# Graph attention layers: mask added ahead of the leaky step, own sums as a column of the value product, relu in an evacuation, loops written out

## What was changed

In layers 1 and 3 VectorE adds the mask to the row sums straight from PSUM, with the running maximum (the mask is -2^100). ScalarE then adds the own sum as a bias and applies the leaky step (Prelu) from SBUF; the maximum goes through the same two steps as a 128x4 tile before it is negated. The own sums come out of the value product as its 129th column. The relu moves from the normalising to the evacuation of the transposed batch, the normalising is shared by VectorE and ScalarE, the values are evacuated on ScalarE instead of VectorE, all four tiles are divided on GpSimd, now in stage b3, and the update of x goes to GpSimd. Layer 3's ELU moves from b3 to b4. `over_steps`, which all four layers call, writes all 20 steps out. The setup also writes the weights with the own column into one tile.

The diff, with declarations, setup and what is only renamed, moved or removed in whole functions left out:

```diff
-RAMP = 6
...
 def over_steps(eng, step):
-    for t in range(RAMP):
-        step(*stages(t // 2, t % 2))
-    with eng.Fori(RAMP // 2, BATCH // 2) as pair:
-        for par in range(2):
-            step(*stages(pair, par))
-    for t in range(BATCH, BATCH + LAGS - 1):
+    for t in range(BATCH + LAGS - 1):
         step(*stages(t // 2, t % 2))
...
+            def scale_values(b):
+                there, used = held(pool, b.n + 1), held(pool, b.n - 1)
+                pool.wait_ge(s["rtotal_ready"], 1)
+                pool.wait_ge(s["rtotal_ready"], there)
+                if last_layer:
+                    pool.wait_ge(s["wh_ready"], there)
+                    if due(used):
+                        pool.wait_ge(s["pv_done"], used)
+                for t in range(TILES):
+                    if last_layer:
+                        out_, in_ = whs[:, b.par, t, :], wh[:, b.par, t, 0:DIM]
+                    else:
+                        out_ = in_ = prob[:, b.par, t, :]
+                    nc.gpsimd.tensor_scalar(out_, in_, rtotal[:, b.par, t:t + 1], 1.0, ALU.mult,
+                                            ALU.mult).then_inc(s["prob_ready"], 1)
+            def update(b):
+                pool.wait_ge(s["elu_ready"], b.n + 1)
+                nc.gpsimd.tensor_tensor(x_rows(X, b), x_rows(X, b), elu[:], ALU.add).then_inc(s["x_updated"], 1)
             def step(b0, b1, b2, b3, b4):
-                if b2:
-                    pool.wait_ge(s["masked"], b2.n + 1)
-                    pool.wait_ge(s["erow_ready"], b2.n + 1)
-                    for t in range(TILES):
-                        if due(4 * b2.n + t - 3):
-                            pool.wait_ge(s["score_ready"], 4 * b2.n + t - 3)
-                        nc.gpsimd.tensor_tensor(base[:, t, :], away[:, b2.par, t * NODES:(t + 1) * NODES],
-                                                e_row[:, b2.par, :], ALU.add).then_inc(s["base_ready"], 1)
-                if b0:
-                    norm.on_pool(nc, pool, b0, s["h_ready"], b0.n - 1)
                 if b0 and not last_layer:
                     if due(b0.n - 1):
                         pool.wait_ge(s["masked"], b0.n - 1)
                     pool.dma_start(adj[:, b0.par, :].rearrange("p (t m) -> p t m", m=NODES),
                                    adj_in[bass.ds(b0.n, 1), :, :].rearrange("b (t p) m -> p (b t) m", p=P)
                                    ).then_inc(adj_got[b0.par], 16)
-                if b2:
...
+                if b3:
+                    scale_values(b3)
+                if b0:
+                    norm.on_pool(nc, pool, b0, (s["xn_dve"], s["xn_act"]), b0.n - 1)
+                if b4:
+                    update(b4)
             over_steps(pool, step)
...
             def masked_scores(b, t):
                 u = 4 * b.n + t
-                there, read = held(dve, u + 1), held(dve, u - 3)
-                dve.wait_ge(s["rise_ready"], 1)
-                dve.wait_ge(s["rise_ready"], there)
-                dve.wait_ge(s["base_ready"], there)
+                if t == 0:
+                    there = held(dve, b.n + 1)
+                    dve.wait_ge(s["erow_psum"], 1)
+                    dve.wait_ge(s["erow_psum"], there)
+                    dve.wait_ge(s["masked"], there)
+                read = held(dve, u - 3)
                 if due(read):
-                    dve.wait_ge(s["exp_ready"], read)
-                nc.vector.tensor_tensor_reduce(score[:, t, :], rise[:, t, :], base[:, t, :], 1.0, -FAR,
-                                               ALU.add, ALU.max, top[:, t:t + 1]).then_inc(s["score_ready"], 1)
-                dve.wait_ge(s["score_ready"], u + 1)
-                nc.vector.tensor_scalar(ntop[:, t:t + 1], top[:, t:t + 1], -1.0, None,
-                                        ALU.mult).then_inc(s["ntop_ready"], 1)
+                    dve.wait_ge(s["leaky_ready"], 1)
+                    dve.wait_ge(s["leaky_ready"], read)
+                nc.vector.tensor_tensor_reduce(score[:, t, :], psR[:, b.par, :],
+                                               away[:, b.par, t * NODES:(t + 1) * NODES], 1.0, -FAR,
+                                               ALU.add, ALU.max, top[:, b.par, t:t + 1]).then_inc(s["score_ready"], 1)
+            def maxima(b):
+                dve.wait_ge(s["score_ready"], 4 * b.n + 4)
+                dve.wait_ge(s["wh_ready"], b.n + 1)
+                if due(b.n):
+                    dve.wait_ge(s["peak_ready"], b.n)
+                nc.vector.tensor_tensor(summit[:], top[:, b.par, :], e_own[:, b.par, :], ALU.add
+                                        ).then_inc(s["summit_ready"], 1)
+            def negated(b):
+                dve.wait_ge(s["peak_ready"], b.n + 1)
+                if due(4 * (b.n - 1)):
+                    dve.wait_ge(s["exp_ready"], 4 * (b.n - 1))
+                nc.vector.tensor_scalar(ntop[:, b.par, :], peak[:], -1.0, None, ALU.mult
+                                        ).then_inc(s["ntop_ready"], 1)
...
...
+            def reciprocals(b):
+                dve.wait_ge(s["exp_ready"], 4 * b.n + 4)
+                nc.vector.reciprocal(rtotal[:, b.par, :], total[:, b.par, :]).then_inc(s["rtotal_ready"], 1)
+            def negatives(b):
                 dve.wait_ge(s["pv_done"], b.n + 1)
                 if due(b.n):
                     dve.wait_ge(s["expneg_ready"], b.n)
                 nc.vector.tensor_scalar(neg[:], psO[:], 0.0, None, ALU.min).then_inc(s["neg_ready"], 1)
+            def elus(b):
+                dve.wait_ge(s["expneg_ready"], b.n + 1)
                 if due(b.n):
                     dve.wait_ge(s["x_updated"], b.n)
-                nc.vector.scalar_tensor_tensor(out=pos[:], in0=psO[:], scalar=0.0, in1=x_rows(X, b),
-                                               op0=ALU.max, op1=ALU.add).then_inc(s["pos_ready"], 1)
+                nc.vector.scalar_tensor_tensor(out=elu[:], in0=expneg[:], scalar=-1.0, in1=psO[:],
+                                               op0=ALU.add, op1=ALU.max).then_inc(s["elu_ready"], 1)
+            def normalise(b):
+                if due(b.n - 1):
+                    dve.wait_ge(s["hT_psum"], b.n - 1)
+                norm.apply_on_dve(nc, dve, xn[:, b.par, :], x_tiles(X, b), b, range(TILES // 2)
+                                  ).then_inc(s["xn_dve"], 1)
...
             def step(b0, b1, b2, b3, b4):
+                if b3:
+                    reciprocals(b3)
+                if b2:
+                    masked_scores(b2, 0)
+                if b4:
+                    negatives(b4)
+                if b2:
+                    masked_scores(b2, 1)
+                    masked_scores(b2, 2)
+                    masked_scores(b2, 3)
+                    maxima(b2)
+                if b4:
+                    elus(b4)
+                if b3 and not last_layer:
+                    evacuate(b3, 1)
+                if b2:
+                    negated(b2)
                 if b0:
                     norm.on_dve(nc, dve, x_tiles(X, b0), b0)
-                if b2 and not last_layer:
-                    copy_values(b2)
-                if b2:
-                    masked_scores(b2, 0)
-                if b3 and not last_layer:
-                    evacuate(b3, 1)
-                if b2:
-                    masked_scores(b2, 1)
-                if b4 and not last_layer:
-                    elu_parts(b4)
-                if b2:
-                    masked_scores(b2, 2)
+                if b1:
+                    mask(b1)
                 if b3 and not last_layer:
                     evacuate(b3, 3)
-                if b2:
-                    masked_scores(b2, 3)
-                if b4 and not last_layer:
-                    update(b4)
-                if b3 and last_layer:
-                    elu_parts(b3)
-                if b1:
-                    dve.wait_ge(s["eown_psum"], b1.n + 1)
-                    if due(4 * (b1.n - 1)):
-                        dve.wait_ge(s["rise_ready"], 4 * (b1.n - 1))
-                    nc.vector.tensor_scalar(e_own[:, b1.par, :], psE[:, 0:TILES], 1.0 - SLOPE, None,
-                                            ALU.mult).then_inc(s["eown_ready"], 1)
-                if b2:
-                    dve.wait_ge(s["exp_ready"], 4 * b2.n + 4)
-                    nc.vector.reciprocal(rtotal[:, b2.par, :], total[:, b2.par, :]).then_inc(s["rtotal_ready"], 1)
-                if b2 and not last_layer:
-                    dve.wait_ge(s["rtotal_ready"], b2.n + 1)
-                    for t in range(TILES // 2):
-                        pr = prob[:, b2.par, t, :]
-                        nc.vector.tensor_scalar(pr, pr, rtotal[:, b2.par, t:t + 1], None,
-                                                ALU.mult).then_inc(s["prob_dve"], 1)
-                if b1:
...
-                if b1 and last_layer:
-                    copy_values(b1)
-                if b3 and last_layer:
-                    update(b3)
+                if b0:
```

(197 more changed lines are left out.)

94 lines of the change are left out of this document (29 added, 65 removed).

## The program it belongs to

```python
Wh = jnp.einsum('bni,io->bno', h, W)
e1 = Wh @ a1
e2 = Wh @ a2
e = e1[:, :, None] + e2[:, None, :]
e = jnp.where(e > 0, e, ALPHA * e)            # ALPHA = 0.2
scores = jnp.where(adj > 0, e, neg)
attention = jax.nn.softmax(scores, axis=2)    # layer 3: axis=1
h_prime = jnp.einsum('bnm,bmo->bno', attention, Wh)
return jax.nn.elu(h_prime)
```

## Baseline

| what | before |
|---|---|
| time, median of 3 | 1224.46 us (1222.31 to 1228.61) |
| span of the profiled execution | 1226.0 us |
| busy share of the span: PE, DVE, ACT, POOL | 78%, 80%, 67%, 69% |
| busy in 497 to 612 us (layer 1), of 115 us: PE, DVE, ACT, POOL | 95.1, 101.2, 87.5, 97.0 us |
| busy in 1060 to 1200 us (layer 3), of 140 us: PE, DVE, ACT, POOL | 107.5, 120.3, 110.3, 121.5 us |
| exponential of a 128x512 tile, ACT, mean | 720 ns |
| copy of a 128x512 tile from PSUM, DVE, mean | 684 ns |
| granted TensorE clock, share of full, in those two stretches | 0.84, 0.87 |

### One profiled run, no edit

The page is one execution under the profiler, slowest core; times in us unless marked ns, Lnnn a source line. Parts: engine busy times, 40 slices in busy tenths (PEclk is TensorE's granted clock), DMA queues, the critical chain, the costliest instruction groups (busy, mean ns, idle before and its releaser), DMA issues. The chain is left out here.

```text
span 1226.0 us, 24969 instructions
## 1 busy us (share of the span) xinstructions
PE 950.7 (78%) x6310; PEld 750.5 (61%) x6340; DVE 977.0 (80%) x2696; ACT 817.5 (67%) x1779; POOL 841.5 (69%) x1060
## 2 busy tenths in 40 slices
PE   3588888778788884688888489889898986687775
PEld 1365555555555552576777466767676775577664
DVE  2678888888888873889898489897988784888885
ACT  1587777777777782687877376556666642877883
POOL 1357677766666685878888388776666752888884
PEclk9999999989989996788889789999999997888888
DMA  6544444334334202232322122112121200000000
GB/s 147 111 96 89 89 90 92 83 78 93 85 87 89 64 11 35 35 53 34 51 34 35 22 31 35 22 32 33 18 34 17 34 1 1 9 27 26 26 26 26
DMA packets 61457, 61.43 MB, mean 50 GB/s; under 512 B 7632, under 2 KB 48720, under 8 KB 61264
## 3 DMA queue, kind: packets, MB, share of 16 engines
q0 software_dynamic: 25344, 25.17, 13.9%
q1 hardware_dynamic: 36048, 35.52, 11.2%
HBM read 56.46 MB, written 4.19 MB: 49 GB/s over the span
## 5 line engine op out<-in xcount | busy, mean ns | idle before, releaser
L257 POOL TENSOR_SCALAR att_prob<-att_prob,att_rtotal 128x512 f32<-128x512 f32 x256 | 173.7, 696 | 104.6 <-DVE att_rtotal L325 104.6
L418 ACT ACTIVATE att_prob<-att_score,att_low 128x512 f32<-128x512 f32 x256 | 184.0, 720 | 74.2 <-DVE att_low L310 73.3
L310 DVE CUSTOM_DVE_ANT_0 att_score<-att_psS,att_away 128x512 f32<-128x512 f32 x256 | 170.7, 684 | 40.0 <-PE att_psS L502 38.7
L680 POOL TENSOR_TENSOR gat_base<-gat_away,gat_e_row 128x512 f32<-128x512 bf16 x128 | 169.5, 1352 | 9.1 <-ACT gat_e_row L878 8.8
L515 PE MATMUL att_psT<-all_kept,att_prob 128*128 128x128 f32 x1024 | 150.0, 290 | 18.3 <-ACT att_probT L425 16.0
L1042 DVE COPY_PREDICATED kinds_chosen<-kinds_is_kind,kinds_psS 128x256 f32<-128x256 uint16 x384 | 135.4, 438 | 33.7 <-PE kinds_psS L1165 33.4
L515 PEld LDWEIGHTS att_psT<-all_kept,att_prob 128*128 128x128 f32 x1024 | 126.8, 150 | 53.0 <-issue 33.8
L719 DVE CUSTOM_DVE_ANT_0 gat_score<-gat_rise,gat_base 128x512 f32<-128x512 f32 x128 | 130.1, 1016 | 21.0 <-ACT gat_rise L818 9.8
L425 ACT ACTIVATE att_probT<-att_psT 128x512 f32<-128x512 f32 x192 | 111.2, 588 | 24.2 <-PE att_psO L529 13.7
L828 ACT ACTIVATE gat_prob<-gat_score,gat_ntop 128x512 f32<-128x512 f32 x128 | 92.0, 720 | 52.8 <-DVE gat_ntop L722 51.5
L1163 PE MATMUL kinds_psS<-kinds_hhi,kinds_ahi 128*128 128x512 f32 x256 | 118.4, 463 | 9.3 <-DVE kinds_not_first L1073 8.4
(11 more groups left out here) (131 smaller groups left out, 2404.3 us busy)
## 6 DMA issues: line engine op xcount, KB each, us to landing
att_adj<-in_adj POOLq DMA_DIRECT2D x16, 512.0 KB, 5.8
att_qs<-att_qhi SPq DMA_DIRECT2D x128, 64.0 KB, 2.0
att_ks<-att_khi SPq DMA_DIRECT2D x128, 64.0 KB, 2.0
gat_adj<-in_adj POOLq DMA_DIRECT2D x16, 512.0 KB, 5.8
kinds_adj<-in_adj POOLq DMA_DIRECT2D x16, 512.0 KB, 5.8
all_x<-in_x SPq DMA_DIRECT2D x16, 256.0 KB, 2.8
att_qs<-att_qlo SPq DMA_DIRECT2D x64, 64.0 KB, 2.0
att_ks<-att_klo SPq DMA_DIRECT2D x64, 64.0 KB, 2.0
```

Source lines behind the costliest of these rows:

```text
L257: nc.gpsimd.tensor_scalar(pr, pr, rtotal[:, nt, hd:hd + 1], 1.0, ALU.mult, ALU.mult).then_inc(s["prob_ready"], 1)
L310: nc.vector.tensor_tensor_reduce(score[:, hd, :], psS[:, hd, :], away[:, b.par, nt * NODES:(nt + 1) * NODES], 1.0, FAR, ALU.add, ALU.min, ...
L418: nc.scalar.activation(prob[:, nt, hd, :], score[:, hd, :], ACT.Exp, bias=low[:, hd:hd + 1], scale=-1.0, accum_out=total[:, nt, hd:hd + 1] ...
L680: nc.gpsimd.tensor_tensor(base[:, t, :], away[:, b2.par, t * NODES:(t + 1) * NODES], e_row[:, b2.par, :], ALU.add).then_inc(s["base_ready" ...
```

## Measured

The kernel now needs 4.4% more time.

The changed kernel takes 1280.42 us (median of 4 runs, 1276.2 to 1281.96), the kernel before 1226.53 us (median of 4, 1222.31 to 1229.11): ratio 1.0435, 95% interval 1.0406 to 1.0464. It is slower.

The account below looks back on a forecast made before the run. It took a chain through POOL and VectorE, no engine full, to bound both attention layers; -32 us (last layer), -5 (first), perhaps -3 (loops written out) and +3 (later end) gave 1187 us, range 1156 to 1217.

Parts of the forecast that it names:

- The loop of the first layer, 11.4 us a batch, -5 us: First graph attention layer: the chain from exponentials through projection, value copy and exponentials takes about 11.4 us against 11.7, -5 us.
- The time to compare with: First graph attention layer before the change: 11.7 us a batch, from one reciprocal to the next.
- The last layer, 9.0 us a batch, -32 us: Last graph attention layer: VectorE's round takes some 9.0 us, ScalarE about 8.5; 2 us less over 16 batches, -32 us.
- The stretched score: Before the change: the score reading POOL's base sum is stretched to 1.02 us, against 0.68 for the like operation from PSUM.
- The loops written out, -3 us: Layers 0 and 2: writing the loops out gives perhaps -3 us.
- The step later at the end, +3 us: Last layer: it now ends a step later, +3 us.
- The table loads, the named way to a slower kernel: Both attention layers: four ScalarE table loads a batch at 1.28 us, kernel about 1315 us; slower given 0.11.

## Afterwards

### Why the prediction was wrong

It forecast 1187 us, faster; the kernel took 1280 us, 4.35% slower than before. The main cause is one wait in the first graph attention layer: ScalarE's copy of the projected values, which the change put ahead of the exponentials, must wait until the product of the same step has read the old content of its buffer, and this ties the whole product into the loop of a batch. The copy sat idle 7.0 us in each batch, and a batch went from 12.3 to 16.9 us, 67 us over the layer. With a third buffer for the values alone the kernel took 1205 us, and with the copy moved behind the exponentials alone 1199 us; the kernel before took 1224 us beside them.

- **The loop of the first layer, 11.4 us a batch, -5 us.** The prediction added up exponentials, reciprocal, scores, ELU, one evacuation, last transpose, projection, value copy, exponentials. This step failed: it let the value copy start when the projection ended. In the diff, copy_values also waits for pv_done of b.n - 1, which in batch t-1 is the product of batch t-3, issued behind the projection in the same step. The rest of the sum was right: with the third buffer, which removes that wait, a batch took 11.6 us, its three parts (to the end of the evacuation, to the end of the projection, copy and exponentials) took 4.8, 2.5 and 3.7 us in one of the shorter batches, where 5, 2.9 and 3.5 were forecast, and the layer's stretch became 7.3 us shorter than before (224.1 to 216.8). Before the change the copy had a like wait, but on VectorE at the top of the next step; there it idled VectorE 6.0 us in all from 530 to 640 us, never over 1.6 at a time.
- **The time to compare with.** The prediction took 11.7 us for a batch before the change; that was one interval, and the mean of fourteen was 12.3. Without the wait the gain was thus 0.6 to 0.7 us a batch (11.6 over nine batches, 11.7 over thirteen), not 0.3.
- **TensorE's clock was left out.** TensorE idled 4.4 us in every batch of the lengthened loop, and the granted clock of the layer lay at 0.69 of 2.4 GHz, part of the time on the 1.2 GHz level; the projection of the values took 1.93 us. With filling matmuls in the idle time, the wait kept, the clock was 0.97, the projection took 1.05 us, and a batch 15.8 us instead of 16.9. So the clock alone gave back 1.1 us, net of the filling; with the wait removed by a third buffer it came back by itself, to 0.94, and the batch fell to 11.6.
- **The last layer, 9.0 us a batch, -32 us.** Right in direction, mis-sized: the part behind the first scaled values became 15.1 us shorter, where -32 and the +3 for the later end were forecast. A batch took 9.8 us, not 9.0, against 11.0; the forecast was VectorE's round alone. VectorE's normalising took 1.45 us, because its first operation runs beside GpSimd's update of x; with the update moved away it took 0.60 us, and a batch 9.6 us. For the remaining 0.6 us the timeline points to ScalarE's leaky steps, which that round does not count; no run isolated this.
- **The stretched score.** The prediction put the score's 1.02 us down to GpSimd's base sums beside it. It fell to 0.68 us, but the change also moved an input to PSUM. The trace of the kernel before parts the two: with both inputs in SBUF the score took 1.43 us beside base sums and 0.69 us for the last tile of the same batch, when they had ended. Right.

```profile
1133.75 0.69 DVE L719 CUSTOM_DVE_ANT_0 gat_score<-gat_rise,gat_base 128x512 f32<-128x512 f32 x1
```

- **The loops written out, -3 us.** Layer 2 with the lead of layer 3 became 2.9 us shorter. From its first normalised tile to layer 3's first statistics it took 330.2 us before and 327.2 to 329.2 in the five traces with the loops written out. Layer 0's 0.8 us is less than the 2.9 by which these five differ there. So 1 to 3 us of layer 2 fit the term; no run isolated it.
- **The step later at the end, +3 us.** From the last reciprocal to the end it took 1226.0 - 1212.4 = 13.6 us before and 1274.4 - 1256.9 = 17.5 us after, +3.9: about right.
- **The table loads, the named way to a slower kernel.** The prediction feared that ScalarE would load tables each time that the leaky step and the exponential take turns. That did not come: three loads in the whole kernel before and after, and the leaky step (712 ns) costs what the exponential does (710 ns). The kernel ended on the slower side by another way, which the prediction did not have.

### What to carry to other kernels

When work moves to another place in an engine's order, list every semaphore it waits for, the ones that free its buffer too, and ask what stands behind it in that order: here a wait for a buffer cost little behind the critical operations and closed a loop in front of them. The sign of it in this trace was a long idle time of every engine once per round, with lower busy shares than before; one more buffer, or a later place, opened the loop. Take a period from many rounds, not from one.

### What the runs showed of the hardware

GpSimd's addition of two SBUF tiles slowed some single-input VectorE operations beside it, small ones too. A normalising operation of 128x128 took 0.34 us alone, and two took 1.45 us together where the first ran beside the 1.26 us update; moving the update away brought the two to 0.60 us. The negation of a 128x4 tile went from 0.17 to 0.57 us when the update was moved beside it, and ended when the update ended (1158.68 and 1158.65 us). It is not so for every operation: in the kernel before, all 128 negations of a 128x1 tile took 0.15 us, also the one that ran wholly beside a base sum on GpSimd.

```profile
1129.67 1.61 POOL L680 TENSOR_TENSOR gat_base<-gat_away,gat_e_row 128x512 f32<-128x512 bf16 x1
1130.30 0.15 DVE L722 TENSOR_SCALAR gat_ntop<-gat_top 128x1 f32<-128x1 f32 x1
```

The Trainium skill, page "GPSIMD Engine Reference", section Specifications, lists GpSimd's SBUF interfaces as shared with VectorE, with contention for VectorE instructions in a two-port mode or with two SBUF inputs. These runs agree that there is contention for some instructions and not for others; which mode these operations ran in, no run here shows.
